# Attention with relative positions: the scores from two full products and four thin ones

## Chip, cores and metric

One core of a Trainium2 chip runs the kernel. The metric is the time on the device from the first to the last instruction of the one launch, in microseconds.

## What is computed

```python
def _L0_conv_ref(x, qkv_w, qkv_b, proj_w, proj_b, rel_pos_h, rel_pos_w):
    B, Hs, Ws, DIM = (8, 32, 32, 768); NH, HD = (12, 64)
    ...
    q, k, v = (qkv[0], qkv[1], qkv[2])             # from x @ qkv_w.T + qkv_b, B x NH x 1024 x 64
    rel_h = get_rel_pos(H, rel_pos_h)              # rel_pos[i - j + 31], 32 x 32 x 64
    rel_w = get_rel_pos(W, rel_pos_w)
    q5 = q.reshape(Bb, NH, H, W, HD)
    rel_h_attn = jnp.einsum('bnhwc,hkc->bnhwk', q5, rel_h)
    rel_w_attn = jnp.einsum('bnhwc,wkc->bnhwk', q5, rel_w)
    bias = rel_h_attn[..., :, None] + rel_w_attn[..., None, :]
    scores = jnp.einsum('bnqd,bnkd->bnqk', q, k) * scale + bias.reshape(Bb, NH, L, L)
    attn = jax.nn.softmax(scores, axis=-1)
    out = jnp.einsum('bnqk,bnkd->bnqd', attn, v)
    ...
    return out @ proj_w.T + proj_b

x = x + _L0_conv_ref(_gn(x), ...)                  # _gn: group norm over 32 groups
```

Everything is single precision. There are 8 images of 1024 tokens and 12 heads of 64, so 96 score matrices of 1024 x 1024.

## The kernel before

There are three stages, one behind the other. `project_qkv` normalises an image and forms q, k and v; q and k are kept as a high part and a low remainder (`q_hi_d`, `q_lo_d`, `k_hi_d`, `k_lo_d` in DRAM), so that products in the fast 32-bit format keep their accuracy. `attend` does the attention for 48 pairs of heads (`NIT`). `project_out` multiplies by the projection and adds x. The diff touches `attend`, the lines of `build` that call it, and one constant.

**A pair in `attend`.** The pair's two heads are e = 0 and 1. The keys are taken in 8 steps of 128 (`KB`). In a step, for each head, `scores` (L852) adds three products into `ps_s` (128 keys x 1024 queries, two halves of 512 columns each): `k_hi` with `q_hi`, `k_hi` with `q_lo`, and `k_lo` with `q_max`. The position bias rides in the rows beside a head's 64: the operands of q hold the bias values of the 32 rows (h) and 32 columns (w) there, and `k_hi` holds one-hot rows. One row of `k_lo` is all ones, so that the negative maximum of a query, which lies in `q_max`, is added too. ScalarE then takes the exponential of a head's scores (`exp`, L697) into one of four slots of `prob`; `values` (L873) multiplies the step before with v into `ps_o`, both heads side by side in 64 columns of the array each; GpSimd adds up the probabilities (`prob_sum`, L632 and L635).

**What is made ahead.** While pair n is in its steps, TensorE also makes, between its products: 32 tiles of the scores of pair n + 1 (`max_tile`, L829, 128 queries x 512 keys into `aux`, from the high parts alone), of which VectorE takes the row maxima (`row_max`, L742; then `negate_max`, a transpose on TensorE, and rows written by a transfer); and the bias values of pair n + 2 (`offsets`, L813: a table product and its low part, four chunks of 512 columns into `aux`). ScalarE copies a chunk in two pieces to `offs` (L652, L654), which goes to `rel_d` in DRAM (`store_offs`) and comes back shifted (`load_rel`, L519: pieces of 32 numbers, 128 bytes, each row of the image from another table row). VectorE splits head 0's rows into high and low (L738, L477), ScalarE and GpSimd head 1's (L662, L477). The list `TILE_AT` says in which steps and places the tiles stand; steps 2 to 7 have them. `aux` has two banks that tiles, offsets, denominators and the transpose share in turn.

**What sets the order.** Each engine's program is written out by hand in `pair(n, ...)`, for three pairs, a loop, and three more. The waits are counts of semaphores. All transfers are issued by SP, in the order of its `pair` (L567). `denominators(n - 1)` stand on TensorE in step 1 of pair n, with four groups of 32 columns side by side, and go through DRAM to be inverted (`reshape_denominators`) before `normalise` (L765) multiplies them on. The six parts of the projection's weight are split in six of the pairs (L718, L796).

## Time and profile before

| | us |
|---|---|
| median of 3 runs | 4141.29 (4140.77 to 4145.56) |
| the profiled execution | 4143.49 |
| its span, first to last instruction | 4141.4 |
| TensorE busy (17552 products) | 3990.3 |
| VectorE busy | 1928.8 |
| GpSimd busy | 1869.3 |
| ScalarE busy | 1735.4 |
| attention, first pair's transpose to the last's | 1281.9 to 3672.5 |

The profile is of one execution. Engines run side by side, so the rows of the table are not to be added. The granted clock of TensorE is 0.99 on the mean.

### The profile page before, as it was taken

Reading aid. Unit: us, or ns where it says so; the run is one execution under the profiler, and the core shown is the slowest. Engines: PE = TensorE matmul, PEld = TensorE weight load, DVE = VectorE, ACT = ScalarE, POOL = GpSimd, SP = SyncE. Lnnn points to the kernel's source line nnn. Section 1 sums busy time; section 2 is a strip of 40 time slices with the busy share of each in tenths; the row PEclk is TensorE's granted clock in tenths of the full one; section 3 lists DMA queues with packets and bytes.
Section 4 is the critical chain, followed back from the end, with each engine's and each line's share of the span. In section 5 each row is a group of like instructions: output and inputs, shape, how many; then the busy total and the mean of one; then the engine's idle time right before and its main releaser. Section 6 shows DMA issues by size and latency. Waiting matters only on the chain. (4 is left out here: it accounts for less than half of the span.)

```text
span 4141.4 us, 54140 instructions
## 1 busy us (share of the span) xinstructions
PE 3990.3 (96%) x17552; PEld 2763.9 (67%) x17552; DVE 1928.8 (47%) x2504; ACT 1735.4 (42%) x1908; POOL 1869.3 (45%) x782
## 2 busy tenths in 40 slices
PE   6999999999988999999999999999999999988999
PEld 5889888898874555555555555555555555546887
DVE  5222212212115655565665665665565566652332
ACT  3212112122115555555555555555555555541111
POOL 1000000000004777777777777777777777770000
PEclk9999999999997999999999999999999999998999
DMA  5333333423335544555544444445555544425554
GB/s 200 124 121 127 138 113 131 145 96 142 108 110 138 126 123 126 128 126 127 124 122 122 122 122 122 122 122 127 128 128 126 125 125 122 116 59 198 193 187 157
DMA packets 446207, 540.51 MB, mean 131 GB/s; under 512 B 237965, under 2 KB 288141, under 8 KB 445001
## 3 DMA queue, kind: packets, MB, share of 16 engines
q1 hardware_dynamic: 446152, 539.79, 45.7%
q8 instruction: 34, 0.56, 0.1%
q14 instruction: 21, 0.16, 0.0%
HBM read 312.02 MB, written 227.26 MB: 130 GB/s over the span
## 5 line engine op out<-in xcount | busy, mean ns | idle before, releaser
L747 DVE TENSOR_REDUCE half_max<-aux 128x1 f32<-128x512 f32 x1504 | 1011.7, 688 | 885.1 <-PE aux L844 865.1
L635 POOL TENSOR_TENSOR prob_sum<-prob_sum,prob 128x1024 f32<-128x1024 f32 x576 | 1371.5, 2411 | 23.3 <-POOL q_lo L477 18.4
L697 ACT ACTIVATE prob<-ps_s 128x1024 f32<-128x1024 f32 x768 | 781.7, 1025 | 826.6 <-PE ps_s L868 807.0
L879 PE MATMUL ps_o<-prob,v 128*64 128x512 f32 x3072 | 743.6, 605 | 0.0
L844 PE MATMUL aux<-k_hi,q_hi 128*128 128x512 f32 x1504 | 579.1, 411 | 2.4 <-DVE half_max L747 2.4
L610 POOL MEMSET offs<- 128x128 f32 x1 | 0.2, 204 | 1198.1 <-POOLq L67 1198.1
L868 PE MATMUL ps_s<-q_hi,k_hi 128*128 128x512 f32 x1536 | 501.1, 407 | 19.5 <-ACT prob L697 19.5
L868 PE MATMUL ps_s<-q_max,k_lo 128*128 128x512 f32 x1536 | 482.3, 395 | 0.0
L632 POOL TENSOR_TENSOR prob_sum<-prob 128x1024 f32<-128x1024 f32 x96 | 227.3, 2390 | 559.3 <-PE aux L900 529.6
L868 PE MATMUL ps_s<-q_lo,k_hi 128*128 128x512 f32 x1536 | 478.4, 392 | 0.0
L347 PE MATMUL ps_qkv<-x_hi,w_hi 128*128 128x512 f32 x1152 | 449.7, 390 | 10.3 <-issue 9.2
L347 PE MATMUL ps_qkv<-x_hi,w_lo 128*128 128x512 f32 x1152 | 449.0, 390 | 0.0
L347 PE MATMUL ps_qkv<-x_lo,w_hi 128*128 128x512 f32 x1152 | 448.9, 390 | 0.0
L844 PEld LDWEIGHTS aux<-k_hi,q_hi 128*128 128x128 f32 x1504 | 263.6, 187 | 249.0 <-issue 190.7
L879 PEld LDWEIGHTS ps_o<-prob,v 128*64 128x64 f32 x3072 | 186.3, 136 | 353.7 <-issue 351.2
L868 PEld LDWEIGHTS ps_s<-q_hi,k_hi 128*128 128x128 f32 x1536 | 276.4, 190 | 149.8 <-ACT prob L697 98.3
L305 DVE SCALAR_TENSOR_TENSOR out_slots<-ps_qkv,bias,out_slots 128x512 fp32r<-128x512 f32 x192 | 143.0, 748 | 492.2 <-ACT out_slots L206 492.2
L206 ACT ACTIVATE out_slots<-ps_qkv,bias 128x512 fp32r<-128x512 f32 x192 | 132.0, 688 | 568.2 <-PE ps_qkv L347 568.1
L868 PEld LDWEIGHTS ps_s<-q_max,k_lo 128*128 128x128 f32 x1536 | 285.0, 188 | 96.6 <-issue 36.5
L868 PEld LDWEIGHTS ps_s<-q_lo,k_hi 128*128 128x128 f32 x1536 | 288.8, 188 | 67.7
L477 POOL TENSOR_TENSOR q_lo<-rel,q_hi 32x1024 fp32r<-32x1024 f32 x96 | 254.2, 2648 | 49.0 <-ACT q_hi L662 28.2
L357 PE MATMUL ps_qkv<-w_hi,x_hi 128*128 128x384 f32 x768 | 257.4, 335 | 1.1 <-DVE w_lo L242 1.1
(84 smaller groups left out, 4604.8 us busy)
## 6 DMA issues: line engine op xcount, KB each, us to landing
rel_d<-offs SPq DMA_DIRECT2D x96, 512.0 KB, 2.9
q_hi_d<-out_slots SPq DMA_DIRECT2D x96, 256.0 KB, 2.1
q_lo_d<-out_slots SPq DMA_DIRECT2D x96, 256.0 KB, 2.3
k_hi_d<-out_slots SPq DMA_DIRECT2D x96, 256.0 KB, 2.1
k_lo_d<-out_slots SPq DMA_DIRECT2D x96, 256.0 KB, 2.3
v_d<-out_slots SPq DMA_DIRECT2D x128, 192.0 KB, 2.1
qp<-q_hi_d SPq DMA_DIRECT2D x48, 512.0 KB, 6.3
qp<-q_lo_d SPq DMA_DIRECT2D x48, 512.0 KB, 7.9
```

The costliest lines, as they stand in the source:

```text
L206: nc.scalar.activation(out_hi[:, s, :].bitcast(F32R), ps[:, g % BANKS, :], ACT.Identity, bias=bias[:, g:g + 1]).then_inc(hi_out, 1)
L305: nc.vector.scalar_tensor_tensor(out_lo[:, s, :].bitcast(F32R), ps[:, g % BANKS, :], bias[:, g:g + 1], out_hi[:, s, :], ALU.add, ALU.subtr ...
L347: last_mm = nc.tensor.matmul(out, w[:, k, cols], x[:, h, k, :], start=(k == 0 and j == 0), stop=(k == CB - 1 and j == 2))
L357: last_mm = nc.tensor.matmul(out, x[:, h, k, toks], w[:, k, cols], start=(k == 0 and j == 0), stop=(k == CB - 1 and j == 2))
L477: engine.tensor_tensor(low, raw_rows, words(high), ALU.subtract).then_inc(rel_lo_done[e], 1)
L632: nc.gpsimd.tensor_tensor(prob_sum[:, e, :], prob[:, e, 0, :], prob[:, e, 1, :], ALU.add).then_inc(sums[e], 1)
L635: nc.gpsimd.tensor_tensor(prob_sum[:, e, :], prob_sum[:, e, :], prob[:, e, kb % SLOTS, :], ALU.add).then_inc(sums[e], 1)
L697: nc.scalar.activation(prob[:, e, kb % SLOTS, :], ps_s[:, e, :], ACT.Exp).then_inc(exp_done, 1)
L747: nc.vector.reduce_max(half_max[:, t:t + 1], aux[:, (t % 2) * HALF:(t % 2 + 1) * HALF], AX_X).then_inc(max_done, 1)
L844: mm = nc.tensor.matmul(aux[:, half * HALF:(half + 1) * HALF], q_hi[s][:, e, qb * P:(qb + 1) * P], k_hi[s][:, e, half * HALF:(half + 1) * ...
L868: mm = nc.tensor.matmul(ps_s[:, e, cols], k[s][:, e, keys], q[s][:, e, cols], start=(j == 0), stop=(j == 2))
L879: mm = nc.tensor.matmul(ps_o[own[e], cols], v[s][:, kb, own[e]], prob[:, e, kb % SLOTS, cols], start=(kb == 0), stop=(kb == KB - 1))
```

## The change

The three products of a score become two, and the rows that are the same for all keys of a kind leave them. `q_pair` holds a head's high part of q in 64 rows and its low part in the other 64; against it stand `k_crossed` (low part above, high part below), so that one product of 128 rows gives q_hi k_lo + q_lo k_hi. `q_biased` holds q's high part, the w bias's low part and its high part; `k_biased` the high part of k and the one-hot rows of w twice. The h bias and the maximum come from a third product: a step of 128 keys covers 4 rows of the image, and `q_local` has in each of four row groups (two heads x two halves) 16 rows of h bias (8 image rows, high and low) and one of maxima, 17 in all. `local_scores` makes four products of 17 rows, one in each group of 32 rows of the array, for the following step, and opens the sums of both heads.

`q_pair` has three buffers, and also serves `offsets` (`qp` goes). The tiles of the maxima have operands of their own, `q_max` and `k_max`, which lie where the projection's weights are split later (`shared`). They stand in steps 0 to 6, each with a bank of its own choice; the offsets stand in bank 0 in steps 1 to 3 and the denominators in bank 1.

The h bias: ScalarE copies the high part, VectorE takes the low part (`h_low`), both are stored, and the shift is a transfer from DRAM to DRAM (`shift_h`), from which the operands are loaded (`load_h_high`, `load_local`). The w bias is stored by columns, loaded shifted in pieces of 64 numbers, and split by ScalarE (`w_high`) and GpSimd (`w_low`); its high part is moved on chip by a transfer (`load_w_high`). The denominators' four transfers are issued by ScalarE. `normalise` is of the pair before, and the six parts of the projection's weight are split by VectorE in the last pair. The loop holds six pairs instead of two.

```diff
-        q_hi = two("q_hi", [P, 2, T], F32R)
-        q_lo = two("q_lo", [P, 2, T], F32R)
-        q_max = two("q_max", [P, 2, T], F32R)
-        k_hi = two("k_hi", [P, 2, T], F32R)
-        k_lo = two("k_lo", [P, 2, T], F32R)
+        q_pair = [sb(f"q_pair{i}", [P, 2, T], F32R) for i in range(3)]
+        k_crossed = two("k_crossed", [P, 2, T], F32R)
+        q_biased = two("q_biased", [P, 2, T], F32R)
+        k_biased = two("k_biased", [P, 2, T], F32R)
+        q_max, k_max = ([shared[:, (2 * a + s) * 2 * T:(2 * a + s + 1) * 2 * T].rearrange("p (e t) -> p e t", e=2)
+                         for s in range(2)] for a in range(2))
+        q_local = two("q_local", [P, NVAR, HALF], F32R)
+        k_local = sb("k_local", [P, 2 * P], F32R)
...
-        qp = sb("qp", [P, 2, T], F32R)
...
+        offs_low = sb("offs_low", [P, 2, T], F32)
+        by_column = lambda rows: rows.rearrange("p e t -> p (e t)").rearrange("p (w e h) -> p e h w", w=WS, e=2)
...
-        TILE_AT = ((), (), (4, 5, 6, 7)) + 3 * ((0, 2, 3, 5, 6, 7),) + ((0, 2, 4, 6, 7), (0, 2, 4, 5, 6))
+        TILE_AT = (((0, 0), (1, 1), (2, 0), (3, 1), (4, 0)),
+                   ((0, 0), (1, 1), (3, 1)),
+                   ((1, 1), (3, 1)),
+                   ((0, 1), (2, 1), (4, 1)),
+                   ((0, 1), (1, 0), (2, 1), (3, 0), (4, 1), (4, 0)),
+                   ((0, 1), (0, 0), (1, 1), (2, 0), (3, 1), (4, 0)),
+                   ((0, 1), (0, 0), (1, 1), (2, 0), (3, 1), (4, 0), (4, 1)),
+                   ())
+        OFFS_AT = ((1, 2), (2, 0), (2, 4), (3, 3))
...
+            def store_h(n, s, e):
+                sp.wait_ge(offs_out, 8 * n + 4 * (e + 1))
+                sp.dma_start(h_scratch[s, e, 0], offs[own[0], e, :]).then_inc(h_stored[e], 16)
+                sp.wait_ge(h_lo_out, 4 * n + 2 * (e + 1))
+                sp.dma_start(h_scratch[s, e, 1], offs_low[own[0], e, :]).then_inc(h_stored[e], 16)
...
+            def shift_h(n, s, e):
+                sp.wait_ge(h_stored[e], 32 * (n + 1))
+                for low in range(2):
+                    src = bass.AP(h_scratch.tensor, ((2 * s + e) * 2 + low) * D * T, [[T, HS], [T + WS, HS], [1, WS]])
+                    dst = h_shifted[s, e].rearrange("(j low) t -> low j t", low=2)[low]
+                    sp.dma_start(dst.rearrange("j (a b) -> j a b", b=WS), src).then_inc(h_shifted_done, 16)
...
+            def load_h_high(n, s):
+                sp.wait_ge(h_shifted_done, H_SHIFTED * (n + 1))
+                src = h_shifted[s].rearrange("e (j low) t -> low j e t", low=2)[0]
+                sp.dma_start(words(q_max[s][top_rows, :, :]), src).then_inc(max_in, 16)
...
+            def load_local(n, s):
+                for g in range(4):
+                    e, half = g // 2, g % 2
+                    rows = slice(32 * g, 32 * g + LOCAL - 1)
+                    src = h_shifted[s, e].rearrange("(v r) t -> r v t", v=NVAR)[:, :, half * HALF:(half + 1) * HALF]
+                    sp.dma_start(words(q_local[s][rows, :, :]), src).then_inc(local_in, 16)
+            def load_max_rows(n, s):
+                sp.wait_ge(max_t_done, n + 1)
+                src = words(mx_t[:, :])
+                for var in reversed(range(NVAR)):
+                    dst = words(q_local[s][LOCAL - 1:P:32, var, :]).rearrange("p (a b) -> p a b", b=P)
+                    sp.dma_start(dst, src).then_inc(max_first_in if var == NVAR - 1 else max_rest_in, 16)
...
+            def pair(n, i):
+                s = i % 2
+                more = before(n, NIT - 2)
+                if positive(SCORES * n):
+                    sp.wait_ge(s_done, SCORES * n)
+                if more:
+                    load_pair(n + 2, (i + 2) % 3)
                 if before(n, NIT - 1):
-                    if positive(SCORES * n):
-                        sp.wait_ge(s_done, SCORES * n)
-                    load_high(n + 1, 1 - s)
-                if before(n, NIT - 2):
-                    store_offs(n + 2, s)
-                if before(n, NIT - 1):
-                    load_low(n + 1, 1 - s)
+                    load_crossed(n + 1, 1 - s)
+                    load_local(n + 1, 1 - s)
+                    load_w_high(n + 1, 1 - s)
                     if positive(KB * n):
                         sp.wait_ge(pv_done, KB * n)
                     load_v(n + 1, 1 - s)
-                if positive(n):
-                    reshape_denominators(n - 1)
+                if more:
+                    sp.wait_ge(tile_done, TILES * (n + 1) + 1)
+                    sp.wait_ge(k_copied, n + 2)
+                    load_max_operands(n + 2, s)
                 if positive(n - 1):
                     store_o(n - 2)
-                if before(n, NIT - 2):
-                    for e in range(2):
-                        sp.wait_ge(rel_lo_done[e], 2 * (n + 2))
-                if isinstance(n, int):
-                    k = wp_part[n]
-                    if k > 0:
-                        sp.wait_ge(wp_lo_done, k)
-                    sp.dma_start(wp_raw[:, :], proj_w_t[k * P:(k + 1) * P, :]).then_inc(wp_in, 16)
-                if before(n, NIT - 3):
-                    load_qp(n + 3)
-                if before(n, NIT - 2):
-                    load_rel(n + 2, s)
+                if more:
+                    store_h(n + 2, s, 0)
+                    shift_h(n + 2, s, 0)
+                    store_h(n + 2, s, 1)
+                    sp.wait_ge(w_lo_done, 2 * (n + 2))
+                    store_w(n + 2, s)
+                    load_w(n + 2, s)
+                    shift_h(n + 2, s, 1)
+                    load_h_high(n + 2, s)
...
+            def w_low(n, s, e):
+                pool.wait_ge(w_hi_done, 2 * n + e + 1)
+                if positive(SCORES * (n - 1)):
+                    pool.wait_ge(s_done, SCORES * (n - 1))
+                nc.gpsimd.tensor_tensor(by_row(q_biased[s][w_rows, e, :]), w_raw[:, e],
+                                        words(by_row(q_max[s][w_rows, e, :])), ALU.subtract).then_inc(w_lo_done, 1)
...
+            def copy_k(n, s):
+                act.wait_ge(max_in, MAX_IN * (n + 1))
+                if positive(SCORES * (n - 1)):
+                    act.wait_ge(s_done, SCORES * (n - 1))
+                nc.scalar.activation(k_biased[s][own[0], :, :], words(k_max[s][own[0], :, :]), ACT.Identity).then_inc(k_copied, 1)
+            def copy_q(n, s, u):
+                act.wait_ge(pair_in, 32 * (n + 1))
+                if positive(SCORES * (n - 1)):
+                    act.wait_ge(s_done, SCORES * (n - 1))
+                nc.scalar.activation(q_biased[s][own[0], :, :], words(q_pair[u][own[0], :, :]), ACT.Identity).then_inc(q_copied, 1)
+            def w_high(n, s):
+                act.wait_ge(w_in, 32 * n + 16)
+                if positive(n - 1):
+                    act.wait_ge(tile_done, TILES * (n - 1))
+                for e in range(2):
+                    nc.scalar.activation(by_row(q_max[s][w_rows, e, :]), w_raw[:, e], ACT.Identity).then_inc(w_hi_done, 1)
...
+                    if kb == 2 and more:
+                        copy_offs(n + 2, 1)
+                    exp(n, kb, 0)
+                    if kb == 1 and more:
+                        copy_offs(n + 2, 0)
+                    if kb == 3 and positive(n):
+                        load_denominators(n - 1)
+                    exp(n, kb, 1)
+                    if kb == 0 and before(n, NIT - 1):
+                        copy_k(n + 1, 1 - s)
                     if kb == 0 and positive(n):
                         copy_output(n - 1)
-                    if kb == 0 and before(n, NIT - 2):
-                        copy_offs(n + 2, (2, 3))
                     if kb == 1 and positive(n):
                         copy_denominators(n - 1)
-                    if kb == 2 and before(n, NIT - 1):
-                        rel_high(n + 1, 1 - s)
-                    if kb == 3 and before(n, NIT - 1):
-                        copy_q(n + 1, 1 - s)
-                    if kb == 5 and isinstance(n, int):
-                        k = wp_part[n]
-                        act.wait_ge(wp_in, 16 * (k + 1))
-                        nc.scalar.activation(wp_hi[:, k, :], wp_raw[:, :], ACT.Identity).then_inc(wp_hi_done, 1)
+                        store_denominators(n - 1)
+                    if kb in (2, 3) and more:
+                        copy_offs(n + 2, kb)
+                    if kb == 4 and positive(n):
+                        store_reciprocals(n - 1)
+                    if kb == 5 and positive(n):
+                        spread_reciprocals(n - 1)
+                    if kb == 5 and before(n, NIT - 1):
+                        copy_q(n + 1, 1 - s, (i + 1) % 3)
+                    if kb == 6 and more:
+                        w_high(n + 2, s)
...
+            def h_low(n, c):
+                e, half, bank = c // 2, c % 2, offs_bank(n, c)
+                cols, at = slice(half * HALF, (half + 1) * HALF), slice(bank * HALF, (bank + 1) * HALF)
+                dve.wait_ge(offs_out, 8 * n + 2 * c + 1)
+                if half == 0 and positive(n):
+                    dve.wait_ge(h_stored[e], 32 * n)
+                nc.vector.tensor_tensor(offs_low[own[0], e, cols].bitcast(F32R), aux[own[0], at], offs[own[0], e, cols],
+                                        ALU.subtract).then_inc(h_lo_out, 1)
...
+                if last:
+                    dve.wait_ge(k_copied, NIT)
+                    dve.wait_ge(w_in, 32 * NIT)
+                    for k in range(CB):
+                        dve.wait_ge(wp_in[k % 4], 16 * (k // 4 + 1))
+                        nc.vector.tensor_copy(wp_hi[:, k, :], wp_slots[k % 4]).then_inc(wp_hi_done, 1)
+                        dve.wait_ge(wp_hi_done, k + 1)
+                        nc.vector.tensor_tensor(wp_lo[:, k, :], wp_slots[k % 4], words(wp_hi[:, k, :]),
+                                                ALU.subtract).then_inc(wp_lo_done, 1)
...
+            def local_scores(n, s, kb):
+                if kb == 0:
+                    pe.wait_ge(local_in, LOCAL_IN * (n + 1))
+                    pe.wait_ge(max_first_in, 16 * (n + 1))
+                if kb == 2:
+                    pe.wait_ge(max_rest_in, 16 * (NVAR - 1) * (n + 1))
+                if positive(SCORES * n + 2 * kb):
+                    pe.wait_ge(exp_done, SCORES * n + 2 * kb)
+                keys = slice(kb % 2 * P, (kb % 2 + 1) * P)
+                for g in range(4):
+                    rows = slice(32 * g, 32 * g + LOCAL)
+                    nc.tensor.matmul(ps_s[:, g // 2, g % 2 * HALF:(g % 2 + 1) * HALF], k_local[rows, keys],
+                                     q_local[s][rows, NVAR - 1 - kb // 2, :], start=True, stop=False)
...
+                k, q = ((k_crossed[s], q_pair[i % 3]), (k_biased[s], q_biased[s]))[j]
                 for half in range(2):
                     cols = slice(half * HALF, (half + 1) * HALF)
-                    mm = nc.tensor.matmul(ps_s[:, e, cols], k[s][:, e, keys], q[s][:, e, cols],
-                                          start=(j == 0), stop=(j == 2))
-                if j == 2:
+                    mm = nc.tensor.matmul(ps_s[:, e, cols], k[:, e, keys], q[:, e, cols], start=False, stop=(j == 1))
...
+            def step(n, i, kb):
+                s = i % 2
+                t = FIRST_TILE[kb]
                 more = before(n, NIT - 2)
...
+                def fill(place):
+                    nonlocal t
+                    if before(n, NIT - 1):
+                        for at, _ in TILE_AT[kb]:
+                            if at == place:
+                                max_tile(n + 1, 1 - s, t, place, kb)
+                                t += 1
+                    for c in range(4):
+                        if more and OFFS_AT[c] == (kb, place):
+                            offsets(n + 2, c, (i + 2) % 3)
+                if kb == KB - 1 and before(n, NIT - 1):
+                    transpose_max(n + 1)
+                fill(0)
+                scores(n, i, 0, kb, 0)
+                fill(1)
+                scores(n, i, 0, kb, 1)
+                fill(2)
+                scores(n, i, 1, kb, 0)
+                fill(3)
+                scores(n, i, 1, kb, 1)
+                fill(4)
+                if kb > 0:
+                    values(n, s, kb - 1)
+                elif positive(n):
                     values(n - 1, 1 - s, KB - 1)
...
+                if kb < KB - 1:
+                    local_scores(n, s, kb + 1)
+                elif before(n, NIT - 1):
+                    local_scores(n + 1, 1 - s, 0)
```

## Rows read from the trace of the kernel before

**Rows 1.** Busy time, granted clock and transfers from the first pair's transpose to the last's.

```profile
core 0: us, PE busy (x) PEld busy (x) DVE busy (x) ACT busy (x) POOL busy (x), PEclk, DMA share, GB/s
1281.90:3672.50 2390.60, 2334.28 (x9799) 1349.34 (x9799) 1431.16 (x1882) 1376.97 (x1406) 1810.21 (x751) 1.00 0.49 123
```

**Rows 2.** Waits of TensorE over the run: in total, times, longest.

```profile
PE aux L900 <- ACT offs L654: 34.8, 45, 0.8
...
PE ps_s L868 <- ACT prob L697: 19.5, 51, 1.8
```

**Rows 3.** TensorE in order of time: start, length, operation, idle before.

```profile
2010.48 1.06 PE L900 MATMUL aux<-prob_sum,ones 128*32 128x512 f32 x8 [0.78 <-ACT offs L654]
2011.48 0.74 PE L868 MATMUL ps_s<-q_hi,k_hi 128*128 128x512 f32 x2
...
2023.20 0.74 PE L844 MATMUL aux<-k_hi,q_hi 128*128 128x512 f32 x2
...
2026.09 0.61 PE L868 MATMUL ps_s<-q_lo,k_hi 128*128 128x512 f32 x2
2026.54 0.39 PE L844 MATMUL aux<-k_hi,q_hi 128*128 128x512 f32 x1
2026.77 0.61 PE L868 MATMUL ps_s<-q_max,k_lo 128*128 128x512 f32 x2
...
2027.54 1.94 PE L879 MATMUL ps_o<-prob,v 128*64 128x512 f32 x8
2029.41 0.74 PE L844 MATMUL aux<-k_hi,q_hi 128*128 128x512 f32 x2
...
2047.85 0.33 PE L850 MATMUL aux<-ident,mx 128*128 128x128 f32 x1
2047.94 0.71 PE L868 MATMUL ps_s<-q_hi,k_hi 128*128 128x512 f32 x2
```

**Rows 4.** TensorE's weight loads in order of time.

```profile
2010.45 0.19 PEld L900 LDWEIGHTS aux<-prob_sum,ones 128*32 128x32 f32 x8 [1.63 <-issue]
...
2015.15 0.20 PEld L879 LDWEIGHTS ps_o<-prob,v 128*64 128x64 f32 x4 [0.34 <-issue]
...
2017.83 0.42 PEld L868 LDWEIGHTS ps_s<-q_lo,k_hi 128*128 128x128 f32 x2
```

**Rows 5.** VectorE in order of time, behind the tile of 2026.54.

```profile
2026.97 1.37 DVE L747 TENSOR_REDUCE half_max<-aux 128x1 f32<-128x512 f32 x2 [0.45 <-PE aux L844]
```

**Rows 6.** Groups of the stretch of rows 1: count, busy us, mean ns, idle before.

```profile
L635 POOL TENSOR_TENSOR prob_sum<-prob_sum,prob 128x1024 f32<-128x1024 f32 x563 | 1341.0, 2411 | 23.3 <-POOL q_lo L477 18.4 <-ACT prob L697 4.1
L747 DVE TENSOR_REDUCE half_max<-aux 128x1 f32<-128x512 f32 x1504 | 1011.7, 688 | 885.1 <-PE aux L844 865.1
L697 ACT ACTIVATE prob<-ps_s 128x1024 f32<-128x1024 f32 x752 | 765.4, 1025 | 806.0 <-PE ps_s L868 786.4 <-POOL prob_sum L635 12.6
...
L477 POOL TENSOR_TENSOR q_lo<-rel,q_hi 32x1024 fp32r<-32x1024 f32 x94 | 249.0, 2649 | 20.7 <-POOL prob_sum L635 19.4
...
L654 ACT ACTIVATE offs<-aux 64x512 f32<-64x512 f32 x184 | 195.7, 1064 | 4.6
...
L652 ACT ACTIVATE offs<-aux 64x512 f32<-64x512 f32 x184 | 107.8, 586 | 188.7 <-PE aux L827 187.5
...
L900 PE MATMUL aux<-prob_sum,ones 128*32 128x512 f32 x368 | 49.0, 601 | 34.8 <-ACT offs L654 34.8
```

**Rows 7.** Transfers of the run: count, size, median us from issue to landing.

```profile
rel_d<-offs SPq DMA_DIRECT2D x96, 512.0 KB, 2.9
...
qp<-q_lo_d SPq DMA_DIRECT2D x48, 512.0 KB, 7.9
...
rel<-rel_d SPq DMA_DIRECT2D x192, 128.0 KB, 7.3
...
den_cols<-den_d SPq DMA_DIRECT2D x47, 8.0 KB, 1.6
```

**Rows 8.** SP's queue in order of time: the maxima's rows.

```profile
2048.53 1.45 SPq L531 DMA_DIRECT2D q_max<-mx_t  x2
```

**Rows 9.** VectorE in order of time, last pair: the last part of the weights.

```profile
3703.57 14.48 DVE L796 TENSOR_TENSOR wp_lo<-wp_raw,wp_hi 128x768 fp32r<-128x768 f32 x1 [15.13 <-ACT wp_hi L718]
```

More of the change, by code:

```diff
@@ L463, in pairs @@
             for n in range(NIT - 3, NIT):
[L464 to L477 removed]
+                pair(n, n % 6)
@@ L829, in max_tile, with offsets @@
-            def max_tile(n, s, t):
+            def offsets(n, c, u):
+                pe.wait_ge(pair_in, 32 * (n + 1))
+                e, half, bank = c // 2, c % 2, offs_bank(n, c)
+                cols, at = slice(half * HALF, (half + 1) * HALF), slice(bank * HALF, (bank + 1) * HALF)
+                if isinstance(n, int) and n < 2:
+                    if 4 * n + c >= 2:
+                        pe.wait_ge(offs_out, 8 * n + 2 * (c - 1))
+                        pe.wait_ge(h_lo_out, 4 * n + c - 1)
+                else:
+                    step, place = OFFS_AT[c]
+                    behind = last_in_bank(0, FIRST_TILE[step] + sum(at < place for at, _ in TILE_AT[step]))
+                    pe.wait_ge(max_done, TILES * (n - 1) + behind + 1)
+                    if c > 0:
+                        pe.wait_ge(offs_out, 8 * n + 2 * c)
+                        pe.wait_ge(h_lo_out, 4 * n + c)
+                nc.tensor.matmul(aux[:, at], table_hi[:, :], q_pair[u][:, e, cols], start=True, stop=False)
+                nc.tensor.matmul(aux[:, at], table_lo[:, :], q_pair[u][:, e, cols], start=False, stop=True).then_inc(offs_done, 1)
@@ L844, in max_tile @@
[L844 to L845 removed]
+                    pe.wait_ge(max_in, MAX_IN * (n + 1))
+                    pe.wait_ge(w_hi_done, 2 * (n + 1))
+                    pe.wait_ge(max_t_done, n)
+                behind = last_in_bank(BANK[t], t)
+                if behind is not None:
+                    pe.wait_ge(max_done, TILES * n + behind + 1)
@@ new lines, in max_tile @@
+                if t == FIRST_TILE[2] and positive(n - 1):
+                    pe.wait_ge(den_out, n - 1)
+                if t == FIRST_TILE[4] + 1 and before(n, NIT - 1):
+                    pe.wait_ge(offs_out, 8 * (n + 2))
+                    pe.wait_ge(h_lo_out, 4 * (n + 2))
+                bank = slice(BANK[t] * HALF, (BANK[t] + 1) * HALF)
+                mm = nc.tensor.matmul(aux[:, bank], q_max[s][:, e, qb * P:(qb + 1) * P],
+                                      k_max[s][:, e, half * HALF:(half + 1) * HALF], start=True, stop=True)
@@ L940, in step @@
-            def step(n, s, kb):
-                t = FIRST_TILE[kb]
-                def tile(place):
-                    nonlocal t
-                    if place in TILE_AT[kb] and before(n, NIT - 1):
-                        max_tile(n + 1, 1 - s, t)
-                        t += 1
-                for i in range(6):
-                    tile(i)
-                    if kb == 1 and i == 3 and before(n, NIT - 2):
-                        offsets(n + 2, (3,))
-                    scores(n, s, i // 3, kb, i % 3)
-                tile(6)
-                if kb == 1 and positive(n):
-                    pe.wait_ge(raw_out, n)
-                values(n, s, kb - 1)
+            pe.wait_ge(max_done, TILES)
@@ L969, in _, with pair @@
+            def pair(n, i):
+                for kb in range(KB):
+                    step(n, i, kb)
             pairs(pe, pair)
```

467 lines of the change are left out of this document (228 added, 239 removed).

## The prediction, made before the changed kernel ran

> **What bounds the kernel now.** I read four views in this order: busy time of the middle stage, what TensorE waited for, TensorE in order of time through one pair of heads, then the other engines and the queue that must keep up with it. In the middle stage TensorE is busy 2334 of 2390.6 us at the full granted clock (1.00, the 2.4 GHz level), GpSimd 1810, VectorE 1431, ScalarE 1377, the transfer engines 0.49 [rows 1]. The reader should see one engine without gaps and three with room. TensorE's own waits there are small: 34.8 us in front of the denominators and 19.5 us for exponentials over the whole run [rows 2]. So a pair of heads costs what TensorE's stream costs. The stretch of [rows 1] runs from the first pair's transpose to the last pair's, 47 periods: 2390.6 / 47 = 50.86 us a pair. What is before and behind them (qkv, output projection) the diff leaves alone.
>
> **The price list.** In the stream a pair of 512-column products starts 0.45 after its forerunner and a single one 0.23 (2026.09, 2026.54, 2026.77) [rows 3]: 0.23 us for each product. The step from 2023.20 to 2029.41 holds 12 score products, 6 tiles and one value block: 6.21 - 18 x 0.23 = 2.07 us for a value block (from 2027.54) with its way in and out. The denominator block takes 1.00 (2010.48 to 2011.48), the transpose 0.09. Check on the pair of before: 96 + 32 + 8 products (136 x 0.23 = 31.28), 8 x 2.07 = 16.56, 1.00 + 0.09, and per pair 0.78 of denominator wait and 0.41 of exponential wait [rows 2] make 50.1; 0.8 of the 50.86 stays unexplained and is carried along.
>
> **What the change removes.** Each step had 3 products x 2 heads x 2 halves = 12. Now 8 are full products and four thin ones of 17 rows stand in four row groups. Removed at 0.23: 4 x 8 = 32 products, 7.36 us a pair. The new pair without the thin products: (64 + 32 + 8) x 0.23 = 23.92, plus 16.56, plus 1.09, makes 41.57.
>
> **What four thin products cost: the unknown.** No row shows row groups. Nearest are column groups: the denominator block has 8 instructions in four groups of 32 columns and takes 1.00; its first weight loads are eight within 0.19 [rows 4], so groups are filled one right behind the other and run side by side. One of its instructions lasts 0.60 [rows 6] where a tile's lasts 0.39 (2026.54 [rows 3]), 0.2 or 512 columns more, so it streams 1024; two of them in each group are 2048 columns / 2.4 GHz = 0.85 of that 1.00, and 0.15 is the block's way in and out. For thin products: one stream of 512 columns (0.21), the same 0.15, and a stagger, since each of the four loads has 128 columns instead of 32 (between value blocks a load of 64 columns follows its forerunner 0.02 later, four within 0.20 [rows 4]; 128 columns would be 0.05, three times 0.15). That is 0.5 a step. From below: no stagger, 0.36. From above: the four one after another, 4 x 0.23 + 0.15 = 1.07. I take 0.5, since both kinds of column groups shown are nearest to it: 4.0 a pair (2.9 to 8.6).
> A rule speaks against it: the Trainium skill, "TensorEngine Tiling (Array Packing)", Key Properties, says a change of tiling mode drains TensorE, and the trace agrees: in the plain stream loads run ahead of their product (2017.83), while the value block's loads begin only when it does (2015.15) [rows 4]. The same skill, "TensorE: Matmul & The Clock Gate", Measured speedup, gives 3.07x for four 32-row tiles of 512 columns; no run here shows that, and by it the block would be 0.92 / 3.07 + 0.15 = 0.45 and the pair 0.4 us shorter than in my sum.
>
> **New stalls.** A tile's reduction starts 0.43 after the tile (2026.54 to 2026.97 [rows 3, 5]) and takes 0.69 [rows 6]; a tile in the same bank can therefore not start sooner than 1.12 to 1.18 behind, and VectorE takes 0.69 for each. The tiles are now in seven steps instead of six, with banks by a table. Steps 0 to 3 keep these distances (neighbours are 0.69 apart, same banks 1.15 or more). Step 4 ends with bank 0 used 0.92 after its last use: 0.26. Steps 5 and 6 open with two tiles side by side, and the third comes 0.92 after the first: 0.3 each; step 6 has a seventh tile, which waits 0.45 more. Together 1.3 a pair. The denominator wait goes: its bank and the copies it waited for are apart now, and 4 products' work lies between. The exponentials: the thin products of the next step open both heads' banks, so they wait for both exponentials of this one; between the last score product and them lies the value block (2.07), against 0.43 + 1.02 + 0.06, so 0.5 to spare where ScalarE is free [rows 6]. In steps 0 to 3 ScalarE also has a 64 x 2048 copy, `copy_output`, and four chunks of offsets at 0.59 + 1.06 = 1.65. Laid end to end, step 1 has exp, chunk, exp = 3.7 us from the moment the first scores are done, and TensorE has an offset chunk, 5 products, values and denominators = 4.7 in it. They fit, with 0.5 to 1 to spare. So P = 41.57 + 4.0 + 1.3 + 0.8 = 47.7 a pair, bounds 46.6 to 52.2 by the thin products alone.
>
> **The covers.** GpSimd: 14 additions of 2.41 and two w splits of 2.65 [rows 6] are 39.0 of 47.7; it begins its additions when the denominators are done (step 0 is 13 x 0.23 + 2.07 + 0.5 = 5.6, step 1 up to there 13 x 0.23 + 2.07 + 1.00 = 6.1: 11.7 into the pair) and ends about 3 into the next, where step 1 asks for them at 10: 7 us of cover, and behind that TensorE would wait for `sums`. VectorE: 32 x 0.69 and four `h_low`, taken like reductions over as many elements, are 25. ScalarE: its 29.3 of before [rows 1] lose a `rel_high` and gain a w split, and it issues five small transfers. SP's queue carries 8.2 MB a pair (summed from the shapes) for 6.3: share 0.49 x 8.2 / 6.3 x 50.86 / 47.7 = 0.68. Two things on it have a date. The q pair for the offsets is issued right after the maxima rows at about -1 us of the pair and is needed at 7; before, it landed 7.9 after its issue behind 1 MB of others [rows 7], so the margin is from 0 to 2. The h rows: last chunk out at 24 us (step 3 starts at 18 by the same reckoning), store 2.9, shift like `rel` 7.3 [rows 7], w's turn in between some 6, load 5: 45, needed at 47.7. Queued behind the wait for the shift is `load_max_rows`, four transfers now for two; only the first must land (small ones take 1.6 [rows 7]) before the next pair's first thin products, 3.9 behind the transpose, of which 0.7 goes before the issue (2047.85 to 2048.53 [rows 3, 8]). DRAM to DRAM is not in the trace: from the same 128-byte pieces into SBUF (7.3) to a read and a write in turn (14.6), in which case 5 us are missing in every pair. I take the lower, since store and load each are nearer to it, and no charge.
>
> **The edges.** Ahead of the first pair ScalarE now copies pair 1's four chunks (4 x 1.65 = 6.6) before TensorE's first tile, and the first thin products wait for the maxima's transfer, which other products covered: +9. In the last pair VectorE splits all six parts of the projection's weights. One such split, beside GpSimd's additions, took 14.48 [rows 9] and ended with them; six with their copies end some 8 after GpSimd, less 2 for a shorter pair: +6. Bounds 0 and +30.
>
> **Sum.** 47 x (47.7 - 50.86) = -148, +15 at the edges: -133. The profiled execution has 4143.5 us (span 4141.4); it is 2.2 above the median of the runs. 4141.3 - 133 = 4008 us.
>
> **The rivals.**
> Row groups run in turn. The thin block is 1.07, the pair 52.2, and 47 x 1.34 + 15 = +78: 4219 us, slower. It decides from 0.86 a block on, where 8 x 0.86 and the 15 at the edges use up what is saved. For it: no row of this kernel has row groups, and the modes change three times a step. Against it: both kinds of column groups do run side by side.
> The transfers take TensorE's place: a late q pair or late h rows add 1 to 3 us to every pair, 4050 to 4140 us. For it: margins of 2 to 3 us at a share of 0.68. Against it: the chain has half a pair, and small transfers were on time.
> Packing is free and the stalls are not there: 46.6 - 1.3 = 45.3 a pair, 47 x -5.6 + 15 = -248: 3893 us, with part of the stalls up to 3940. GpSimd at 39.0 would still fit.
> No gain in sum: stalls and edges eat the saving, 4133 to 4150.
>
> **How the numbers follow.** My case (0.4 to 0.65 a block, small waits; 3940 to 4050 us) 0.55; transfers 0.18; better than mine 0.08; no gain 0.05; slower, mostly by row groups in turn or a h chain late by over 5 us, 0.14. A measurement of this kernel tells 0.2% (8 us) from no change. Faster 0.81, same 0.05, slower 0.14. The range must hold the first two cases and a part of the third: 3920 to 4135; within my case 3940 to 4050.
>
> **What would show it.** Right: TensorE without gaps, transposes 47 to 48 apart, thin block some 0.5 between its first start and the next full product, waits on `half_max` of about 60 us in the run and no wait on `exp`. Wrong: four thin products 0.23 apart; TensorE waiting for `q_pair`, `q_local` or `q_max` from a transfer; ScalarE's `w_high` waiting for its transfer so that step 7's exponentials are late; GpSimd's sums late at the denominators.

## The result, and the profile after

The changed kernel takes 4152.49 us, the median of 20 runs (4134.55 to 4166.73), and the kernel before beside it 4143.02 (4140.08 to 4145.56). The ratio is 1.0027, 95% interval 1.0020 to 1.0034: slower by 0.3%, where 3.2% faster was predicted. The runs of the changed kernel also lie further apart, 32 us against 5. The profiled execution has 4161.4 us, its span 4159.6.

First the page of the changed kernel: busy times, and the granted clock and the transfers in 40 slices.

```profile
PE 3902.9 (94%) x17552; PEld 2571.1 (62%) x17552; DVE 1749.0 (42%) x2511; ACT 1848.7 (44%) x1902; POOL 1875.6 (45%) x778
...
PEclk9999999999987999999999999999999999998999
DMA  5333423424347777777777777677677777725554
```

Then the stretch from the first pair's transpose to the last's, in the columns of [rows 1].

```profile
1293.08:3683.73 2390.65, 2246.30 (x9783) 1159.10 (x9784) 1247.24 (x1873) 1482.45 (x1396) 1810.92 (x748) 0.97 0.71 159
```

By chance the stretch is as long as in [rows 1], but it is filled differently. TensorE is busy 88 us less, the granted clock is 0.97 instead of 1.00, and the transfer share, forecast at 0.68, is 0.71 instead of 0.49. TensorE is now idle for 144 us where it was for 56, and what it does takes longer at the lower clock.

The transposes (now line 991) tell where. Before, they stand 50.8 us apart, but for the first three periods and the last two (48.8 to 52.8). After, 46.6 in the first pair and 45.4 in the last period, 48.8 to 51.1 in the ordinary ones (but 48.0 in the second and 52.8 in one), and 56.0 to 59.6 in six, each six pairs behind the one before: those in which the loop returns. The first pair has no denominators of a pair before it, the last period no bias for a pair behind it. 47.7 was forecast for all. The edges are as priced: the first transpose is 11.2 later (forecast 9), and from the last transpose to the end it takes 475.9 instead of 468.8 (forecast 6 more).

TensorE in order of time in an ordinary pair, from the thin block that opens step 3 to the one that opens step 5.

```profile
2014.22 0.51 PE L1005 MATMUL ps_s<-q_local,k_local 17*128 17x512 f32 x4
2014.66 0.50 PE L985 MATMUL aux<-shared 128*128 128x512 f32 x1
2014.99 0.63 PE L1023 MATMUL ps_s<-q_pair,k_crossed 128*128 128x512 f32 x2
...
2020.07 0.51 PE L1005 MATMUL ps_s<-q_local,k_local 17*128 17x512 f32 x4 [0.16 <-ACT prob L800]
...
2021.73 0.49 PE L985 MATMUL aux<-shared 128*128 128x512 f32 x1 [0.27 <-ACT offs L725]
2022.06 0.61 PE L1023 MATMUL ps_s<-q_biased,k_biased 128*128 128x512 f32 x2
2024.29 0.50 PE L985 MATMUL aux<-shared 128*128 128x512 f32 x1 [1.61 <-DVE half_max L854]
...
2028.55 0.51 PE L1005 MATMUL ps_s<-q_local,k_local 17*128 17x512 f32 x4
...
2034.62 0.50 PE L1005 MATMUL ps_s<-q_local,k_local 17*128 17x512 f32 x4
...
2041.31 0.51 PE L1005 MATMUL ps_s<-q_local,k_local 17*128 17x512 f32 x4
```

The thin block is what it was to be: its first start to the next product is 0.44 us, and the product behind that follows 0.33 later instead of 0.23. The step that goes wrong is step 4, from 2020.07 to 2028.55: 8.48 us, where 14 x 0.23 + 2.07 + 0.5 + 0.26 = 6.05 was the sum. Its tile at 2024.29 waits 1.61 for a maximum. Two steps from the same pair without such a wait: step 5 is 6.07 (sum 6.1), step 7, which ends at 2045.88, is 4.57 (sum 4.5). Over the pairs 5 to 41, the median of step 4 is 8.62, and those of the other seven steps are within 0.1 of their sums. So I follow the maxima back, on VectorE in order of time,

```profile
2020.53 0.68 DVE L846 TENSOR_TENSOR offs_low<-aux,offs 64x512 fp32r<-64x512 f32 x1 [1.75 <-ACT offs L723]
2023.44 0.25 DVE L871 RECIPROCAL rec_cols<-den_cols 128x16 f32<-128x16 f32 x1 [2.23 <-DMA den_cols<-den_d]
2023.61 3.89 DVE L854 TENSOR_REDUCE half_max<-aux 128x1 f32<-128x512 f32 x6
```

and from there to ScalarE in order of time (ACTq is its queue for transfers), which has issued `den_cols`.

```profile
2009.14 0.53 ACTq L762 DMA_DIRECT2D den_d<-den  x1
...
2018.48 0.32 ACTq L766 DMA_DIRECT2D den_cols<-den_d  x1
2019.00 1.02 ACT L800 ACTIVATE prob<-ps_s 128x1024 f32<-128x1024 f32 x1 [1.85 <-DMA den_d<-den]
```

The reader sees a chain. The denominators' 8 KB leave ScalarE at 2009.14; it may load them back only once they lie in DRAM, which is 9.3 us later, and it stands 1.85 us in front of an exponential for it. The load is not there before 2023.4, for which VectorE stands 2.23 us. Behind that wait in VectorE's program are step 4's maxima, and so TensorE stands too. Over the run, ScalarE's wait shows in nine pairs and VectorE's in 39 (in total, times, longest; the fortieth, 18.8 us, is in the last pair):

```profile
ACT prob L800 <- DMA den_d<-den: 16.1, 9, 2.1
DVE rec_cols L871 <- DMA den_cols<-den_d: 127.5, 40, 18.8
```

The landing times show what else is under way (median us from issue to landing).

```profile
q_pair<-q_lo_d SPq DMA_DIRECT2D x48, 512.0 KB, 6.6
shared<-q_hi_d SPq DMA_DIRECT2D x48, 512.0 KB, 15.6
...
h_shifted_d<-h_d SPq DMA_DIRECT2D x192, 128.0 KB, 3.3
...
o_d<-o SPq DMA_DIRECT2D x48, 512.0 KB, 17.1
...
den_cols<-den_d ACTq DMA_DIRECT2D x47, 8.0 KB, 5.6
```

At the head of this pair SP issues thirteen transfers in 9 us (1995.63 to 2004.38), 4.75 MB by their sizes: q's two parts, `k_crossed`, the local rows, w, v, the operands of the maxima (`shared<-q_hi_d`, `shared<-k_hi_d`) and the output. The last land 16 to 17 us after their issue, and the denominators come in the middle: 5.6 us for the load, where it was 1.6 in [rows 7], on SP's queue.

The long pairs show gaps of another kind: TensorE in order of time at the pair's end, then stretches of 2 us there (columns of [rows 1]).

```profile
2045.88 0.51 PE L1005 MATMUL ps_s<-q_local,k_local 17*128 17x512 f32 x4
2050.72 0.79 PE L985 MATMUL aux<-shared 128*128 128x512 f32 x1 [4.34 <-issue]
...
2059.27 3.62 PE L1037 MATMUL ps_o<-prob,v 128*64 128x512 f32 x7 [2.32 <-issue]
```

```profile
2050.00:2052.00 2.00, 1.28 (x3) 1.09 (x4) 0.45 (x1) 0.00 (x0) 2.00 (x1) 0.50 1.03 215
2052.00:2054.00 2.00, 2.00 (x6) 1.52 (x6) 0.93 (x2) 0.16 (x1) 1.78 (x2) 0.50 1.04 225
2054.00:2056.00 2.00, 2.00 (x7) 1.52 (x5) 1.30 (x2) 0.86 (x1) 1.92 (x1) 0.51 1.01 221
2056.00:2058.00 2.00, 0.95 (x3) 0.13 (x1) 0.77 (x2) 1.79 (x2) 0.00 (x0) 1.00 1.08 178
2058.00:2060.00 2.00, 0.73 (x2) 0.23 (x4) 0.00 (x0) 1.15 (x1) 0.00 (x0) 0.84 1.29 158
2060.00:2062.00 2.00, 2.00 (x7) 0.46 (x3) 0.00 (x0) 0.00 (x0) 0.00 (x0) 0.50 0.69 94
```

"issue" means that TensorE waited for nothing that the profile shows. The loop's body is now six pairs. (A transfer counts where it starts, so its share can pass 1 in a short stretch.) With the first gap of every return, and with the second of three of the six, the granted clock falls to 0.50, the 1.2 GHz level, for some microseconds. The same is seen behind part of step 4's gaps. Added up over windows of 2 us from 1294 to 3594, TensorE is at the lower level for 127 us, which costs at most half of that.

TensorE's waits over the run, in total, times and longest, put the two kinds together.

```profile
PE aux L985 <- DVE half_max L854: 75.6, 39, 3.2
...
PE aux L985 <- issue: 25.5, 6, 4.5
...
PE ps_o L1037 <- issue: 17.4, 6, 3.2
```

### The profile page after: what moved, and what is told of

Read it like the earlier page. It is cut to its first block and busy times, and to the rows that moved or that the text cites. A ratio compares the mean times of both kernels' runs of the same rounds, so it can differ in the third digit from the quotient of the medians.

```text
span 4159.6 us, 54531 instructions
## 1 busy us (share of the span) xinstructions
PE 3902.9 (94%) x17552; PEld 2571.1 (62%) x17552; DVE 1749.0 (42%) x2511; ACT 1848.7 (44%) x1902; POOL 1875.6 (45%) x778
## 5 line engine op out<-in xcount | busy, mean ns | idle before, releaser
L800 ACT ACTIVATE prob<-ps_s 128x1024 f32<-128x1024 f32 x768 | 776.4, 1025 | 815.1 <-PE ps_s L1023 786.7
L985 PE MATMUL aux<-shared 128*128 128x512 f32 x1504 | 656.9, 450 | 117.8 <-DVE half_max L854 75.6
L985 PEld LDWEIGHTS aux<-shared 128*128 128x128 f32 x1504 | 284.8, 194 | 360.7 <-DVE half_max L854 211.7
L1023 PE MATMUL ps_s<-q_pair,k_crossed 128*128 128x512 f32 x1536 | 496.3, 405 | 0.0
L1023 PE MATMUL ps_s<-q_biased,k_biased 128*128 128x512 f32 x1536 | 491.0, 401 | 0.0
L1248 PE MATMUL ps_y<-o_hi,shared 128*128 128x512 f32 x1152 | 356.0, 390 | 25.6 <-DVE o_lo L1210 25.6
L1023 PEld LDWEIGHTS ps_s<-q_biased,k_biased 128*128 128x128 f32 x1536 | 296.3, 193 | 60.6
L1023 PEld LDWEIGHTS ps_s<-q_pair,k_crossed 128*128 128x128 f32 x1536 | 293.7, 194 | 51.4 <-issue 2.2
L680 POOL TENSOR_TENSOR q_biased<-offs_low,shared 32x1024 fp32r<-32x1024 f32 x96 | 278.4, 2900 | 77.9 <-ACT shared L752 53.7
L1005 PEld LDWEIGHTS ps_s<-q_local,k_local 17*128 17x128 f32 x1536 | 75.1, 182 | 325.7 <-issue 226.8
L1248 PEld LDWEIGHTS ps_y<-o_hi,shared 128*128 128x128 f32 x1152 | 217.0, 188 | 72.3 <-DVE o_lo L1210 27.3
```

Of the source, the lines that this page charges most:

```text
L680: nc.gpsimd.tensor_tensor(by_row(q_biased[s][w_rows, e, :]), w_raw[:, e], words(by_row(q_max[s][w_rows, e, :])), ALU.subtract).then_inc(w_ ...
L800: nc.scalar.activation(prob[:, e, kb % SLOTS, :], ps_s[:, e, :], ACT.Exp).then_inc(exp_done, 1)
L985: mm = nc.tensor.matmul(aux[:, bank], q_max[s][:, e, qb * P:(qb + 1) * P], k_max[s][:, e, half * HALF:(half + 1) * HALF], start=True, stop ...
L1023: mm = nc.tensor.matmul(ps_s[:, e, cols], k[:, e, keys], q[:, e, cols], start=False, stop=(j == 1))
L1248: mm = nc.tensor.matmul(ps[:, g, :], w[:, k, cols], o[:, h, k, :], start=(k == 0 and j == 0), stop=(k == CB - 1 and j == 2))
```

## The experiments

The theory after the trace: two things that I had not priced took the gain, the denominators' late transfers through two in-order engines, and the return of a six-pair loop. Rivals: the transfer load as such (share 0.71) slows the pair; the thin products cost more than they show; the loop has nothing to do with the long pairs.

**The loop unrolled.**

```diff
-            with engine.Fori(0, NIT // 6 - 1) as j:
-                for i in range(6):
-                    pair(6 * j + 3 + i, (3 + i) % 6)
-            for n in range(NIT - 3, NIT):
+            for n in range(3, NIT):
                 pair(n, n % 6)
```

> The changed kernel with its 48 pairs written out, no loop. Theory A (fetching the six-pair loop's instructions again at every return): the six long periods between transposes (56.0 to 59.6 us where the others are 49 to 51) shrink to 49 to 51, TensorE's waits put down to issue (25.5 us at the tiles, 17.4 us at the values) go, the time falls by 40 to 60 us, to 4090 to 4112. Theory B (the denominators' late transfers alone make the loss): the long periods are pairs in which those transfers were latest, and stay; the time moves by under 10 us. Theory C (the mode changes of the thin products): no change.

Measured: 4080.41 us (4078.57 to 4092.19), 0.986 of the kernel before (0.9844 to 0.9877). No pair is over 51.2, the mean is 49.10, and no wait on issue is left in the pairs. The other wait stands as it was, in TensorE's waits of this kernel:

```profile
PE aux L982 <- DVE half_max L851: 75.4, 44, 2.9
```

So the long pairs are the loop's. The gain of 72 us (83 between the two profiled executions) is more than the 40 to 60 expected and more than the six returns: their pairs were 8.6 longer than this kernel's ordinary ones, 52 us, and the ordinary pairs fell too, from 50.0 to 49.2 on the mean. With the same waits, the lower clock followed less often (0.99 over the pairs instead of 0.97).

**The maxima's operands loaded later in SP's queue**, which takes 1 MB out of the burst ahead of the denominators.

```diff
                     load_v(n + 1, 1 - s)
-                if more:
-                    sp.wait_ge(tile_done, TILES * (n + 1) + 1)
-                    sp.wait_ge(k_copied, n + 2)
-                    load_max_operands(n + 2, s)
                 if positive(n - 1):
                     store_o(n - 2)
...
                     shift_h(n + 2, s, 1)
+                    sp.wait_ge(tile_done, TILES * (n + 1) + 1)
+                    sp.wait_ge(k_copied, n + 2)
+                    load_max_operands(n + 2, s)
                     load_h_high(n + 2, s)
```

> The changed kernel with one thing moved on SP's queue: the loads of the next maxima's operands (1 MB) go from before the h stores to just before the last h load. Theory B (the denominators' small transfers stand behind the 5 MB that SP issues at the head of a pair, so VectorE, blocked in order, takes the maxima late in step 4): den_d and den_cols land 3 to 5 us sooner, VectorE's wait for den_cols falls from 127.5 us to under 40, TensorE's weight loads wait for half_max under 130 us instead of 211, the time falls by 80 to 160 us. If instead the share of the transfer engines (0.72) as such is what slows TensorE, nothing changes, since the bytes are the same. Theory A alone: under 10 us.

Measured: 4040.29 us (4036.24 to 4042.91), 0.9756 (0.974 to 0.9772). The pair is 47.0, flat, but for the first two and the last (46.0, 47.4, 45.5) and the six long ones (55.9 to 58.2). Landing times of this kernel:

```profile
shared<-q_hi_d SPq DMA_DIRECT2D x48, 512.0 KB, 6.0
...
o_d<-o SPq DMA_DIRECT2D x48, 512.0 KB, 14.2
...
den_cols<-den_d ACTq DMA_DIRECT2D x47, 8.0 KB, 2.4
```

VectorE's waits on `den_cols`, 39 in the pairs after the change (108.7 us), are gone but for one at the very end. In the pairs TensorE has no wait on a maximum left, and the return stands alone:

```profile
PE aux L984 <- issue: 23.9, 6, 4.2
PE ps_o L1036 <- issue: 15.5, 6, 3.2
```

In the profiled executions the gain is 125 us (4161.4 to 4036.2). The waits on the maxima, gone now, are 75.6 of it, and the lower clock, 46 us instead of 127, at most half of the 81; the other 9 are not placed.

This kernel also lets the price of a return be taken apart. The long pairs are 60.3 us over 6 x 47.0, 10.05 each. The two gaps are 39.4 / 6 = 6.6 of it. The lower clock (46 us in windows of 2 us, 5 of them in the first pair, all others at the returns) costs at most 41 / 2 / 6 = 3.4, since some 5 of the 41 fall into the gaps themselves. That is 10.0 at most.

**The waiting instructions placed later, the transfers as they are.**

```diff
-                    if kb == 3 and positive(n):
-                        load_denominators(n - 1)
                     exp(n, kb, 1)
+                    if kb == 3 and positive(n):
+                        load_denominators(n - 1)
...
-                    if kb == 3 and positive(n):
+                    if kb == 4 and positive(n):
                         invert_denominators(n - 1)
```

> The changed kernel with the order of two instructions changed and all transfers as they are: ScalarE issues the load of the denominators after the second exponential of step 3 instead of before it, and VectorE inverts after the maxima of step 4 instead of before them. Theory B in its narrower form (it is the place of the wait in VectorE's and ScalarE's order that costs): the wait in step 3 and 4 goes, the time falls by 80 to 160 us, though the reciprocals come some 4 us later and normalise may wait at the end of the pair (up to 2 us a pair, 90 us, given back). Theory A alone: no change.

Measured: 4040.92 us (4038.82 to 4042.53), 0.9757 (0.974 to 0.9773): the same as with the operands later, pairs of 47.0 (the edges apart) and six of 56.0 to 58.2. The transfer stays late, and nobody waits for it: landing times, and VectorE's waits (the one left is in the last pair).

```profile
den_cols<-den_d ACTq DMA_DIRECT2D x47, 8.0 KB, 5.0
```

```profile
DVE rec_cols L871 <- DMA den_cols<-den_d: 19.8, 1, 19.8
```

That tells the cause from the transfer load: all the bytes and their order on SP's queue are those of the changed kernel. The two moved waits, ScalarE's and VectorE's, are not told apart by it, but the unrolled kernel points to VectorE's: there ScalarE waits for the store in front of an exponential once (1.6 us) and VectorE for the load 46 times (138.4 us), and TensorE's wait on the maxima is as long (75.4).

**The kernel before with a loop of six pairs.**

```diff
-            with engine.Fori(1, NIT // 2 - 2) as j:
-                pair(2 * j + 1, 1)
-                pair(2 * j + 2, 0)
+            with engine.Fori(0, NIT // 6 - 1) as j:
+                for i in range(6):
+                    pair(6 * j + 3 + i, (3 + i) % 2)
```

> The kernel before with six pairs in its loop instead of two, nothing else. Theory A: a loop of six pairs costs 6 to 10 us at each of six returns, 40 to 60 us, so 4180 to 4200; periods between transposes are 50.8 but for each sixth, which is 56 to 60. If the long periods of the changed kernel come from anything else in it, this one runs as the kernel before within 8 us.

Measured: 4169.54 us (4164.93 to 4173.3), 1.0069 (1.0052 to 1.0086). The direction is right, and the size, 27 us, about half of what was expected. Pairs stay at 50.8, six are 53.9 to 55.8. TensorE's waits show one gap per return instead of two:

```profile
PE ps_s L868 <- issue: 18.4, 6, 3.4
```

3.1 a return, and 0.6 for the clock (7 us at the lower level in all six), against 3.8 by the periods. That is 23 us, and the profiled execution, 4164.9, the fastest of the four, is 23 above the kernel before; the 27 are of the median.

The profile also counts the packets in which instructions come, by queue: packets, MB, share. First the page of the kernel before, then of this one.

```profile
q8 instruction: 34, 0.56, 0.1%
q14 instruction: 21, 0.16, 0.0%
```

```profile
q8 instruction: 120, 1.97, 0.2%
q14 instruction: 95, 0.77, 0.1%
```

Between 1600 and 3550 us, inside the loop, the kernel before has none of them and this one 152. At each of the six returns one of 16 KB starts between 0.1 us before and 0.6 behind the beginning of TensorE's gap.

**Unrolled, and the operands later**, the first two edits together.

> The changed kernel with both edits together: the 48 pairs written out, and the loads of the next maxima's operands after the h stores. If the two losses are separate: pairs flat at 47.0 us, as between the returns of the loop in the run with the loads alone moved, last transpose 47 x 47.0 = 2209 us behind the first, and 4040 less six returns at 9 to 11 us: 3975 to 3985 us. If moving the loads only helped because it gave the fetch of instructions free transfer engines, or the other way round, the gains overlap and the time stays over 4010.

Measured: 3977.40 us (3974.84 to 3978.98), 0.9594 (0.9581 to 0.9607), the fastest of all. Pairs of 46.9 to 47.2, but for the first two and the last (46.1, 47.4, 45.5), and no long ones. Busy times from the first transpose on (columns of [rows 1]):

```profile
1293.10:3500.00 2206.90, 2182.78 (x9788) 1133.97 (x9788) 1237.55 (x1875) 1481.58 (x1396) 1812.14 (x748) 1.00 0.79 172
```

At a transfer share of 0.79, more than in any other run here (0.68 was forecast, from the bytes alone), the clock is full and TensorE is idle for 24 of 2207 us.

**The four thin products in one row group**, on the kernel just told.

```diff
-                nc.scalar.activation(prob[:, e, kb % SLOTS, :], ps_s[:, e, :], ACT.Exp).then_inc(exp_done, 1)
+                nc.scalar.activation(prob[:, e, kb % SLOTS, :], ps_s[:, e, :], ACT.Exp, scale=0.01).then_inc(exp_done, 1)
...
-                    rows = slice(32 * g, 32 * g + LOCAL)
+                    rows = slice(0, LOCAL)
```

> As the run before it, but the four thin products of a step all take their operands from the first row group (rows 0 to 16), so they can't stand side by side; the bias and maxima of the other three are then those of the first, and the exponential is of a hundredth of the score, so that it stays finite. If row groups run side by side in the changed kernel: the block of thin products goes from 0.44 to about 0.92 us or more, 8 x 0.48 = 3.8 us a pair, pairs of 50.8, 180 us more than the run before it: 4140 to 4180. If they ran one after another anyway, or the block's price is only the change of modes: within 20 us of it.

Measured: 4230.38 us (4228.77 to 4235.23), 1.0204 (1.0188 to 1.0219); pairs of 52.40 against 46.94. More than expected, since the block is longer; an exponential takes 1025 ns with the factor as without. TensorE in order of time, with the four products in one group,

```profile
2000.12 1.19 PE L1001 MATMUL ps_s<-q_local,k_local 17*128 17x512 f32 x4
2001.24 0.50 PE L981 MATMUL aux<-shared 128*128 128x512 f32 x1
```

and in four groups:

```profile
2001.05 0.50 PE L1001 MATMUL ps_s<-q_local,k_local 17*128 17x512 f32 x4
2001.48 0.50 PE L981 MATMUL aux<-shared 128*128 128x512 f32 x1
```

1.12 against 0.43, and 8 x 0.69 = 5.5 is the difference of the pairs.

## Why the prediction was wrong

**What held.** The price list carried over to the new pair: steps without an unforeseen stall come out within 0.1 us, with the small ones at the tiles' banks (0.26 to 0.75 in steps 4 to 6) as priced. The thin block, forecast at 0.5 between 0.36 and 1.07, is 0.44, and 0.1 more on its way out. From the 3.07x of the Trainium skill, "TensorE: Matmul & The Clock Gate", Measured speedup vs the span model, the estimate was 0.45; the 0.44 agrees. In one group the block is 1.12, so the rival's 1.07 was priced rightly too; it was not the case. The pair of 47.7 is 46.94 where nothing disturbs it: the 0.8 carried along from before did not come (41.57 + 4.0 + 1.3 = 46.87). The h chain and the q pair were in time, and DRAM to DRAM landed in 3.3 us where 7.3 was the lower bound. Edges of 15 were 18. With 46.94 and 18 the sum gives 4141.3 - 47 x 3.92 + 18 = 3975; the kernel without the two losses takes 3977.

**The step that failed** is in the part on new stalls: "The denominator wait goes", and with it the cover for ScalarE ("it issues five small transfers") at no price. TensorE's old wait in front of the denominators did go. But the small transfers had moved from SP's queue to ScalarE's and their waits into the programs of two engines that work in order. I looked at how long those engines are busy, and not at what they stand in front of. The 1.6 of [rows 7] was in my sums for the maxima's rows alone; for the denominators I had only "small transfers were on time" among the rivals. Their load takes 5.6 behind the burst at the pair's head, and the store before it holds ScalarE up in nine pairs. Queued behind these waits are step 4's maxima and an exponential, and TensorE waits for the former. With the lower clock that sometimes follows, it is some 112 us: both ways of undoing it, the transfers earlier or the waits later, give 4040 for 4152.

A rule of the Trainium skill fits this: "DMA: Bandwidth & Descriptors", Queues, rings and completion order, says that SP's and ScalarE's queues run on the same 16 transfer engines, and that a transfer's completion is signalled only after every earlier write of its engine, whichever queue it came from. The trace agrees so far that the 8 KB land in 2.4 us with 1 MB fewer ahead of them and in 5.6 with it; which part of this mechanism it is, no run here shows.

**The second loss had no term at all.** That the loop holds six pairs instead of two stood in the description, and in no step of the sum. It costs 63 us once the first loss is gone (4040.3 to 3977.4; the kernel before beside the two took 4142.1 and 4145.1, so 3 us of that are uncertain), 60 of it at the six returns. In the other order the loop gives 72 (4152.5 to 4080.4) and the operands 103 (to 3977.4): the two losses are separate but for some 9 us. The Trainium skill, "Runtime: NRT & Kernel Launch", Instruction fetch mechanics, says that a branch to a target that is not at hand must fetch it before the engine goes on, without a price. The trace agrees: in the pairs, gaps on issue stand at the returns of the six-pair loops alone, 3.1 us in the kernel before with such a loop and 7.2 in the changed one (6.6 with the operands later), and there are none without the loop. At each of the changed kernel's twelve gaps a packet of instructions of 16 KB starts between 0.7 us before and 1.1 behind its beginning. That TensorE waits for these packets is likely by that, but no view names the wait.

**The rivals.** "The transfers take TensorE's place" came nearest in kind, a late transfer in every pair, and would have covered 4050 to 4140. But it named the two large transfers with a date, which were in time; the late ones have 8 KB, and the way to TensorE leads through VectorE's order. That the share itself is not the cause is shown by the fastest kernel, which has the highest. By its time alone the kernel lies 2 us beyond "No gain in sum" (4133 to 4150, chance 0.05), but not by that rival's mechanism: the stalls at the banks and the edges came out near their prices. The sign that I had named, some 60 us on `half_max`, was nearly met, by 75.6, and for another reason: not 0.3 us at the tiles' banks in many steps (those stand on the weight loads now, 124.9 us of waits with the operands later), but 39 waits of 1.9 on the mean in step 4. A total alone would have passed as right.

**What stays open:** why a return costs the changed kernel two gaps and the kernel before one. At 2050 to 2060 the transfer engines are full (1.01 to 1.29), and instructions come through them too; with the six-pair loop in the kernel before, the share in the gap was 0.07. The second packet of 16 KB of a return starts 3.0 to 3.6 us behind the beginning of the first gap there, and 9.2 to 10.1 in the changed kernel, where it meets the second gap. That the load delays it was not tried by itself. Nor is it shown why the runs of the changed kernel scatter by 32 us; the clock fell behind some of step 4's gaps and not behind others, which would do it.

## What to carry to other kernels

Price every wait that an edit puts into an in-order engine's program by the landing time at the load of that moment, and ask what stands behind it; VectorE, busy for 52% of the stretch, still held up TensorE. Where a transfer must go behind a burst, the wait for it can be moved later, or part of the burst behind it: here either gave back the same 112 us. A longer loop body can have a price per return that the kernel with the short one doesn't show, so look at the periods one by one, not at their mean.

## What was not expected of the hardware

Returns of a loop with six pairs in its body stop TensorE for 3.1 us (kernel before) or 7.2 us in two gaps (changed kernel), and in the changed kernel the granted clock falls to 0.50 for some microseconds at each of them; returns of the two-pair loop show nothing, and while it runs no packet of instructions comes. The load of 8 KB lands in 1.6 us (SP's queue, kernel before); on ScalarE's queue it takes 5.6 with 4.75 MB issued ahead of it on SP's, and 2.4 with 1 MB less. Four products of 17 rows run side by side in 0.44 us, mode change included, and take 1.12 in one row group. Transfers from DRAM to DRAM in pieces of 128 bytes land faster (3.3 us for 128 KB) than such pieces did from DRAM into SBUF before, at another place of the pair (7.3 [rows 7]).
